# Four layers of cross attention and feed-forward on eight cores: A1's keys prepared in A0 and F0, and F0's quantization chunks moved

## The chip, the cores and the metric

The kernel runs on the 8 cores of one Trainium2 chip. Each core works alone on two of the 16 batches (256 tokens) and there is no traffic between cores. The metric is device microseconds of the slowest core; a run's time is one execution, and a kernel's time is the median of its runs.

## The reference

`x` is 16 x 128 x 256, the context `ctx` 16 x 128 x 64, all in float32. Four times over, a cross attention on the layer-normed `x` is added to `x` and then a feed-forward on the layer-normed `x`:

```python
x = x + _L0_xattn_ref(_layernorm(x), ctx, ctx, Wc, bc)          # A0: 16 heads of 16
x = x + _L0_ffn_ref(_layernorm(x), ...)                         # F0: 8 experts of 176, top 2, and a shared one of 352
x = x + _L1_xattn_ref(_layernorm(x), ctx, ctx)                  # A1: 32 heads of 8, 8 groups
x = x + _L1_ffn_ref(_layernorm(x), ...)                         # F1: 32 experts of 128, top 8 of 4 groups
x = x + _L2_xattn_ref(_layernorm(x), ctx, Wq, Wkv_expand, Wout) # A2: own keys and values, causal
x = x + _L2_ffn_ref(_layernorm(x), w_gate_up, w_proj)           # F2: weights quantized to -1, 0, 1 times a group's mean
x = x + _L3_xattn_ref(_layernorm(x), ctx, ctx)                  # A3: like A1
x = x + _L3_ffn_ref(_layernorm(x), ...)                         # F3: like F0, with sigmoid scores
```

A0, A1 and A3 take `ctx` itself as keys and values. F2's weights are quantized in groups of 64: the scale is the mean of the absolute values of the group, and each weight becomes the nearest of -1, 0 and 1 (in scales).

## The kernel before

Each engine has a program written out by hand, and semaphores tie them together. The stages run in the order A0, F0, A1, F1, A2, F2, A3, F3. A float32 operand of a product is used as a high part (rounded to fp32r) and a low part (what is left), so one product is three matmuls.

**F0's blocks.** The feed-forward walks over blocks of 128 hidden units, 14 in F0. For block i, PE does gate and up (L1465, L1467), a product that spreads the routing weights to the units (L1482), and, two or more blocks late, the down product (L1508; the last ones L1535). ScalarE does SIL (L784) behind the gate, VectorE multiplies gate and up into AV (L1114) and weighs AV by the routing weight (L1121). The spreading products share the bank B4, so the one of block i waits for the weighing of block i-1. A block takes about 2.4 us of PE where nothing waits.

**The weights' pipeline.** SP loads the gate and up weights of a block into WS (L390, four buffers, each waits for the low part of four blocks earlier) and its down weights into WD (L396, eight buffers, each waits for the down product of eight blocks earlier). ScalarE makes the high part WH (L654) as soon as a down product has freed the buffer, POOL the low part WL (L531, two instructions to a block). SP's queue is in order: a load that stands late in its program is issued late.

**A1's keys.** VectorE lays the context out in KU (keys(), L884 to L887, four instructions), PE turns it in four transposes into a bank (L1271), and ScalarE copies it into KS1 in four strips (L666). Before the change VectorE does this in F0 at block 8, PE and ScalarE at block 9 (KEYS1_AT, in the bank B5, which the quantization of F0 uses too). ScalarE waits for PE's transposes ahead of the first strip.

**F2's weights** are quantized in 12 chunks of 512 columns beside other stages; three of them, 0 to 2, in F0. A chunk goes through six steps: Qa, ScalarE takes the absolute value QU of the raw chunk QA (L708); one block later Qg, its sign QG (L711), and Qs, PE's group sum (L1328) and VectorE's scaled copy QS of it (L1038); two blocks later Qd, VectorE's QD and QM (L1042, L1045); three later Qr, its QS and QM (L1048, L1051); four later Qo, the product WQ (L1055). QUANT_AT gives the block of a chunk's Qa: 3, 6 and 9 before. QA has two buffers: SP loads chunks 0 and 1 ahead of F0, and chunk c from 2 on where its own loop over the weights reaches an index that is tied to the block at which chunk c-2 begins, `before` being c-2:

```python
if before < TQ_F0:
    after = QUANT_AT[F0][0][before] + 3 + AHEAD + RAW
```

with AHEAD = 5 and RAW = 4. A chunk's steps stand in each engine's program behind that block's own work, and SIL of the next block stands behind Qa on ScalarE.

Of the kernel before, what the change touches and what calls it, by code (L numbers as in the profile page):

```python
# [204 lines left out]

FIRST_TILE_EARLY = ("F1", "F3")

KEYS1_AT = 9
HOUSE_AT = 5
MASKS_AT = (10, 12)  # L210
KEYS2_AT = 4
# [13 lines left out]

QUANT_AT = {F0: (range(3, 3 + 3 * TQ_F0, 3), 0), F1: ((7, 11, 15, 19, 23, 26, 29), TQ_F0 + TQ_A1)}

QUANT_STEPS = (("Qa", 0), ("Qg", 1), ("Qs", 1), ("Qd", 2), ("Qr", 3), ("Qo", 4))  # L230

# [7 lines left out]
def build(nc, x, ctx, lw, bias_c, bias_r, bias_g, wb, qw, out):  # L239
    stack = ExitStack()  # L240
    with stack:
# [407 lines left out]
        def _(act):  # L649
# [7 lines left out]
                act.wait_ge(S.ld_lw, 16)  # L657
                nc.scalar.copy(LW[:, 0, LW_PARTS[part]], LWRAW[:, LW_PARTS[part]]).then_inc(S.lwh, 1)

            def keys(name, bank):  # L660
                a = ATT[name]
                act.wait_ge(S.kt, key_index(name) + 1)
                act.wait_ge(S.pad, key_index(name) + 1)
                for g in range(a.ng):
                    row = slice(g * a.slot, g * a.slot + a.rows + 1)
                    last = nc.scalar.copy(KS1[name][row, :, bass.ts(g, P)],  # L666
                                          bank[row].rearrange("p (n k) -> p n k", n=UNITS))
                last.then_inc(S.k2, 1)

            def first_silu():  # L670

# [107 lines left out]
            def experts(f):  # L779
                def silu(i):  # L780
                    n = f.step + i
                    act.wait_ge(S.gate, n + 1)
                    ge(act, S.mul, n - 2)
                    nc.scalar.activation(SIL[:, n % 3], B[n % 2][:, 0:T], ACT.Silu).then_inc(S.sil, 1)  # L784

                def hidden_high(i):
                    n = f.step + i
                    act.wait_ge(S.mul, n + 1)
                    ge(act, S.ss, i - 1)
                    nc.scalar.activation(SQ[:, i % 2], AV[:, n % HELD], ACT.Square).then_inc(S.sq, 1)  # L790
                    ge(act, S.dn, n - 2)
                    nc.scalar.copy(AH[:, n % 3], AV[:, n % HELD]).then_inc(S.ah, 1)

                def token_weights():
                    turned = 1 if f is F0 else 2
                    act.wait_ge(S.wtt, turned)
                    nc.scalar.copy(WT[:], B[4][:, 0:T]).then_inc(S.wtk, 1)

                for i in range(f.n):
                    silu(i)  # L800
                    if f is F0 and SPLIT_IN_WC + i < RING:
                        split_high(SPLIT_IN_WC + i)
                    if f is F2:
                        if i >= 1:
                            hidden_high(i - 1)
                        continue
                    for b in downs_of_step(f, i - 1):
                        if f.w + b + RING < NW:
                            split_high(f.w + b + RING)
                    if weighed(f) and i == TURN_AT:  # L810
                        token_weights()
                    if f is F0 and i == KEYS1_AT:
                        keys("A1", B[5])
                    if f is F0 and i in MASKS_AT:
                        rounded_mask(MASKS_AT.index(i))
                    for stage, c in quant_stages(f, i):
                        quant(stage, c)
                    if f is F1:
                        own_keys(i - KEYS2_AT)
                if f is F2:  # L820
                    hidden_high(f.n - 1)
# [32 lines left out]
        def _(dve):  # L854
# [202 lines left out]
            def attention(a, to_stats=None, before=None):  # L1057
                if not a.own_kv:
                    dve.wait_ge(S.qpad, a.index + 1)
                    for n in range(2):  # L1060
                        queries(a, n)
                if before is not None:
                    finish(before, 1, a.stats)
                on = a.index // 2 * UNITS
                for stage, n, s in ORDER[a.name]:
                    u0, q0 = a.unit + n, a.step + n * a.ng
                    if stage == "F":
                        dve.wait_ge(S.f, q0 + s + 1)
                        maxima = slots(QX[:, n], a)[:, :, :, a.rows]
                        jn = 4 // a.ng  # L1070
                        of_step = B[s % 2][:].rearrange("p (j g k) -> p j g k", j=jn, g=a.ng)
                        maxima = maxima[:, s * jn:(s + 1) * jn]
                        nc.vector.tensor_reduce(maxima, of_step, AX, ALU.max).then_inc(S.mx, 1)  # L1073
                        if n < 2 and s == a.ng - 1:
                            queries(a, n + 2)
                    if stage == "O":
                        b, cols = n // 2, bass.ts(n % 2, P)
                        if a.to_x and n == 2:
                            dve.wait_ge(S.qhi, a.unit + 2)
                            normalise(to_stats, 0, slice(0, D), S.ln_xn)  # L1080
                        dve.wait_ge(S.tb, u0 + 1)
                        bank = B[4 + TURNED[a.name].index(("O", n)) % 2]
                        got = bank[:, 0:a.ng * P].rearrange("p (g j c) -> p g j c", g=a.ng, j=4)
                        rd = RD[:, n % 2, 0:4 * a.ng].rearrange("p (g j) -> p g j", j=4)
                        nc.vector.reciprocal(rd, got[:, :, :, a.d]).then_inc(S.rd, 1)
                        dve.wait_ge(S.rd, u0 + 1)
                        dst = ON[:, n % 2] if a.to_x else AO[:, b, cols]
                        done = nc.vector.tensor_tensor(dst.rearrange("p (g j d) -> p g j d", g=a.ng, j=4), got[:, :, :, 0:a.d],
                                                       rd.unsqueeze(3).to_broadcast([P, a.ng, 4, a.d]), ALU.mult)
                        if a.to_x:  # L1090
                            done.then_inc(S.on, 1)
                            dve.wait_ge(S.on, on + n + 1)
                            done = nc.vector.tensor_tensor(X[:, b, cols], X[:, b, cols], ON[:, n % 2], ALU.add)
                        done.then_inc(S.o, 1)
                        if a.to_x and n % 2:
                            dve.wait_ge(S.o, u0 + 1)
                            stats(to_stats, b)
                    if stage == "Qs":
                        quant("Qs", n, B[4 + TURNED[a.name].index(("Qs", n)) % 2])
                    if stage == "Qk":  # L1100
                        for part in ("Qd", "Qr", "Qo"):
                            quant(part, n)
# [5 lines left out]
            def experts(f, to_stats=None):  # L1108
# [45 lines left out]
                for i in range(f.n):  # L1154
                    late = [b for b in BETWEEN[i] if b < i] if weighed(f) else []
                    for b in late:
                        weigh(b)
                    mul(i)
                    if weighed(f):
                        for b in BETWEEN[i] + AFTER[i]:  # L1160
                            if b not in late:
                                weigh(b)
                        if i == 0:
                            route(2)
                    if f is F2 and i >= 1:
                        low(i - 1)
                    if f is F1:
                        if i < 4:
                            route(i + 2)
                        if i >= LAG + 1:  # L1170
                            add(i - LAG - 1)
                        if i == KEYS2_AT:
                            own_keys()
                    if f is F0 and i == KEYS1_AT - 1:
                        keys("A1")
                    for stage, c in quant_stages(f, i):
                        if stage in ("Qs", "Qd", "Qr", "Qo"):
                            quant(stage, c, B[5 if f is F0 else 6], True)
# [77 lines left out]
        def _(pe):  # L1256
# [177 lines left out]
            def experts(name):  # L1434
# [110 lines left out]
                for i in range(f.n + behind):  # L1545
# [14 lines left out]
                    if weighed(f) and i == TURN_AT:  # L1560
                        weights_turned()
                    if f is F0 and i == KEYS1_AT:
                        ge(pe, S.q_s, sum(1 for j in QUANT_AT[F0][0] if j + 1 < KEYS1_AT))
                        keys("A1", B[5])
                    for stage, c in quant_stages(f, i):
                        if stage == "Qs":
                            if f is F0 and i >= KEYS1_AT:
                                pe.wait_ge(S.k2, 2)
                            elif f is F0:
                                pe.wait_ge(S.re, 1)  # L1570
                            else:
                                pe.wait_ge(S.kv_out, NT)
                            ge(pe, S.q_s, c)
                            quant(c, B[5 if f is F0 else 6])
# [98 lines left out]
```

## Time and profile before

| | us |
|---|---|
| median of 3 runs | 324.51 |
| lowest and highest run | 324.3 and 339.58 |
| the profiled execution | 325.9 |
| its span, core 4 (the slowest) | 324.1 |
| spans of the eight cores | 321.3 to 324.1 |

| engine | busy us | share of the span |
|---|---|---|
| PE | 301.5 | 93% |
| PE's weight loads | 249.5 | 77% |
| VectorE (DVE) | 204.3 | 63% |
| ScalarE (ACT) | 161.0 | 50% |
| GpSimd (POOL) | 134.6 | 42% |

The shares are means over the whole program; a stage can have another limit. F0 lies between about 33 and 73 us of the span. The span is measured from the first to the last instruction; the time of an execution also has what lies around it. Times in rows are microseconds from the span's start.

### The profile page before, as it was taken

To read this page: it belongs to the slowest core of one execution; us is meant where nothing else is said; L and a number is where in the kernel's file an instruction comes from. 1 tells how busy PE (TensorE), PEld (TensorE's weight loads), DVE (VectorE), ACT (ScalarE), POOL (GpSimd) and SP (SyncE) were. 2 spreads that over 40 slices of the span, in tenths; PEclk is the share of its full clock that TensorE was granted. 3 is DMA by queue.
4 is the path that set the end of the run, shared out by engine and by line. 5 is a ranking of instruction groups with operands and counts; after the bars stand their busy time and mean duration, and the time that the engine had idled before them with its cause. 6 is when DMAs were issued, how large, how long until landed. Compare 5 with 4: busy or idle time off the path is not lost.

```text
span 324.1 us, 6284 instructions; the slowest of 8 cores (321.3 to 324.1 us)
## 1 busy us (share of the span) xinstructions
PE 301.5 (93%) x2140; PEld 249.5 (77%) x2140; DVE 204.3 (63%) x528; ACT 161.0 (50%) x339; POOL 134.6 (42%) x219
## 2 busy tenths in 40 slices
PE   6798999899999999999999985989999989999996
PEld 4657989785556898999999974867799655589895
DVE  5636656798754463988899986464654875453233
ACT  3695454752774335456655422366256277533310
POOL 4095998791131044977665651031102131103510
PEclk9999799999999799999999998799999999999999
DMA  6571466964120025588777780000000022003200
GB/s 145 179 162 52 117 130 170 228 139 114 48 79 4 3 71 141 141 212 197 184 183 193 207 216 17 0 2 0 2 1 3 0 71 60 2 0 97 68 0 32
DMA packets 21038, 29.76 MB, mean 92 GB/s; under 512 B 2832, under 2 KB 11408, under 8 KB 20880
## 3 DMA queue, kind: packets, MB, share of 16 engines
q1 hardware_dynamic: 21008, 29.37, 35.3%
q8 instruction: 17, 0.28, 0.4%
q14 instruction: 13, 0.11, 0.1%
HBM read 29.10 MB, written 0.26 MB: 91 GB/s over the span
## 4 chain that ended last, share of the span: by engine, by line
PE 73%; DVE 9%; ACT 6%; issue 5%; DMA 3%; POOL 2%; SPq 0%; DVEq 0%; ACTq 0%; POOLq 0%
PE B L1465 16%; PE B L1506 8%; PE B L1467 8%; PE B L1265 5%; PE B L1377 4%; PE B L1508 4%; PE B L1362 4%; PE B L1353 4%; PE B L1340 3%; PE B L1462 2%; PE B L1410 2%; DMA QA<-qw 2%; DVE QX L1073 2%; PE B L1535 1%; DMA X<-x 1%
## 5 line engine op out<-in xcount | busy, mean ns | idle before, releaser
L531 POOL TENSOR_TENSOR WL<-WS,WH 128x256 fp32r<-128x256 f32 x124 | 89.6, 747 | 86.0 <-ACT WH L654 85.7
L1465 PE MATMUL B<-XT,WH 128*128 128x256 f32 x496 | 111.5, 305 | 0.0
L1465 PEld LDWEIGHTS B<-XT,WH 128*128 128x128 f32 x496 | 84.1, 195 | 2.1 <-issue 0.4
L1467 PE MATMUL B<-XT,WL 128*128 128x256 f32 x248 | 65.8, 287 | 0.0
L784 ACT ACTIVATE SIL<-B 128x256 f32<-128x256 f32 x70 | 27.0, 385 | 75.8 <-PE B L1465 73.0
L1114 DVE TENSOR_TENSOR AV<-B,SIL 128x256 f32<-128x256 f32 x70 | 29.4, 421 | 39.4 <-PE B L1465 33.6
L1467 PEld LDWEIGHTS B<-XT,WL 128*128 128x128 f32 x248 | 48.5, 195 | 1.1
L1073 DVE TENSOR_REDUCE QX<-B 128x4 fp32r<-128x512 f32 x48 | 31.6, 688 | 18.4 <-PE B L1353 17.7
L654 ACT CAST WH<-WS 128x512 fp32r<-128x512 f32 x62 | 37.7, 616 | 0.3 <-DMA WS<-wb 0.3
L1506 PE MATMUL B<-WD,AV 128*128 128x256 f32 x136 | 35.0, 379 | 1.2 <-DVE X L1141 1.2
L734 ACT ACTIVATE EX<-B 128x512 f32<-128x512 f32 x48 | 29.1, 607 | 13.9 <-PE B L1362 8.4
L1265 PE MATMUL B<-KS_A,IDENTR 128*128 128x512 f32 (+1 forms) x124 | 34.3, 398 | 0.0
L467 POOL TENSOR_TENSOR RS<-VE,HALF 128x1 f32<-128x1 f32 x16 | 9.1, 566 | 52.0 <-DVE VE L870 52.0
L1506 PEld LDWEIGHTS B<-WD,AV 128*128 128x128 f32 x136 | 23.3, 189 | 3.8 <-issue 1.0
L1141 DVE SCALAR_TENSOR_TENSOR X<-B,WGT,X 128x256 f32<-128x256 f32 x60 | 26.0, 474 | 0.0
L1265 PEld LDWEIGHTS B<-KS_A,IDENTR 128*128 128x128 f32 x124 | 21.5, 193 | 3.6 <-issue 0.8
L1340 PE MATMUL B<-IDENT,QX 128*128 128x128 f32 x128 | 20.2, 284 | 2.8 <-ACT KS_A L666 1.4
L1508 PE MATMUL B<-WD,AV 128*128 128x256 f32 x88 | 21.9, 379 | 0.0
L1377 PE MATMUL B<-EX,VU_A 128*32 128x128 f32 x384 | 20.4, 285 | 0.7 <-ACT EX L734 0.7
L1362 PE MATMUL B<-QXT,KS_A 128*128 128x512 f32 x40 | 19.7, 492 | 1.0 <-ACT QXT L730 1.0
L1340 PEld LDWEIGHTS B<-IDENT,QX 128*128 128x128 f32 x128 | 15.6, 145 | 6.3 <-DVE QX L1073 2.0
L1353 PE MATMUL B<-KS_A,QXT 128*128 128x512 f32 (+1 forms) x48 | 16.6, 399 | 1.6 <-ACT QXT L723 0.6
(195 smaller groups left out, 464.0 us busy)
## 6 DMA issues: line engine op xcount, KB each, us to landing
WS<-wb SPq DMA_DIRECT2D x62, 256.0 KB, 3.4
WD<-wb SPq DMA_DIRECT2D x62, 128.0 KB, 3.4
QA<-qw SPq DMA_DIRECT2D x12, 256.0 KB, 4.4
LWRAW<-lw SPq DMA_DIRECT2D x1, 1072.0 KB, 10.1
X<-x SPq DMA_DIRECT2D x2, 128.0 KB, 3.0
out<-X SPq DMA_DIRECT2D x2, 128.0 KB, 1.8
BC<-bias_c SPq DMA_DIRECT2D x1, 128.0 KB, 9.9
CTX<-ctx SPq DMA_DIRECT2D x1, 64.0 KB, 2.7
```

Source lines behind the costliest of these rows:

```text
L531: last = nc.gpsimd.tensor_tensor(WL[:, idx % RING, cols], WS[:, idx % RAW, cols], WH[:, idx % RING, cols].bitcast(F32), ALU.subtract)
L654: nc.scalar.copy(WH[:, idx % RING], WS[:, idx % RAW]).then_inc(S.whi, 1)
L1073: nc.vector.tensor_reduce(maxima, of_step, AX, ALU.max).then_inc(S.mx, 1)
L1265: nc.tensor.matmul(bank[:, 0:of.shape[1]], by, of, start=True, stop=True)
L1340: last = nc.tensor.transpose(bank[:, tokens(j)], QX[:, n, tokens(j)].bitcast(F32), IDENT[:])
L1353: last = nc.tensor.matmul(B[s % 2][:, bass.ts(i, w)], QXT1[:, n % 2, tokens(j)], keys, start=not a.own_kv, stop=True, skip_group_check=a.o ...
L1362: last = nc.tensor.matmul(B[2 + s % 2][:], KS1[a.keys][:, n, tokens(s)], QXT2[:, n % 2], start=True, stop=True)
L1377: last = nc.tensor.matmul(B[6 + n % 2][bass.ts(j, STRIP), tokens(s)], values_of, EX[:, (q0 + s) % 4, tokens(j)], start=True, stop=True, sk ...
L1465: last = nc.tensor.matmul(bank[:, 0:T], WH[:, k, at], x, start=first, stop=final)
L1467: nc.tensor.matmul(bank[:, 0:T], WL[:, k, at], x, start=False, stop=False)
L1506: last = nc.tensor.matmul(B[4 + n % 2][:, bass.ts(t, D)], hidden, WD[:, idx % RING], start=True, stop=True)
L1508: last = nc.tensor.matmul(B[6 + t][:, 0:D], hidden, WD[:, idx % RING], start=i == 0, stop=i == f.n - 1)
```

## The change

VectorE's keys("A1") moves from F0's block 8 into A0, behind the first two blocks of queries and ahead of the first maximum. PE's four transposes move from behind block 9 to behind block 2 (KEYS1_AT is 2), and now wait for the router's scores in B5 to have been read (S.re) and not for the group sums. ScalarE copies one strip at each of the blocks 2 to 5, not four at block 9. F0's chunks begin at blocks 5, 7 and 9, and their group sums wait for the last strip (S.k2). The formula for SP's loads is not touched, but it reads the table of the chunks.

```diff
-KEYS1_AT = 9
+KEYS1_AT = 2
-QUANT_AT = {F0: (range(3, 3 + 3 * TQ_F0, 3), 0), F1: ((7, 11, 15, 19, 23, 26, 29), TQ_F0 + TQ_A1)}
+QUANT_AT = {F0: ((5, 7, 9), 0), F1: ((7, 11, 15, 19, 23, 26, 29), TQ_F0 + TQ_A1)}
...
-            def keys(name, bank):
+            def keys(name, bank, *strips):
...
-                for g in range(a.ng):
+                for g in strips or range(a.ng):
...
-                last.then_inc(S.k2, 1)
+                    if g == a.ng - 1:
+                        last.then_inc(S.k2, 1)
...
-                    if f is F0 and i == KEYS1_AT:
-                        keys("A1", B[5])
+                    if f is F0 and 0 <= i - KEYS1_AT < ATT["A1"].ng:
+                        keys("A1", B[5], i - KEYS1_AT)
...
+                if a.index == 0:
+                    keys("A1")
...
-                    if f is F0 and i == KEYS1_AT - 1:
-                        keys("A1")
...
                     if f is F0 and i == KEYS1_AT:
-                        ge(pe, S.q_s, sum(1 for j in QUANT_AT[F0][0] if j + 1 < KEYS1_AT))
+                        pe.wait_ge(S.re, 1)
                         keys("A1", B[5])
...
-                            if f is F0 and i >= KEYS1_AT:
+                            if f is F0:
                                 pe.wait_ge(S.k2, 2)
-                            elif f is F0:
-                                pe.wait_ge(S.re, 1)
```

The order of the instructions on three engines shows it. First ScalarE at F0's blocks 8 to 10, before: SIL of block 8 comes first, KS_A is A1's keys, QU and QG belong to chunk 2, and a wait for ld_q0 is one for SP's load.

```order
L784 ACTIVATE SIL<-B 128x256 [waits mul,gate]
L654 CAST WH<-WS 128x512 [waits dn,w0]
L654 CAST WH<-WS 128x512 [waits dn,w1]
L784 ACTIVATE SIL<-B 128x256 [waits mul,gate]
L654 CAST WH<-WS 128x512 [waits dn,w2]
L666 CAST KS_A<-B 25x4x128 [waits pad,kt]
L666 CAST KS_A<-B 25x4x128 x3
L708 ACTIVATE QU<-QA 128x512 [waits q_r,q_m,ld_q0]
L784 ACTIVATE SIL<-B 128x256 [waits mul,gate]
```

and the same place after the change (QG is now chunk 1's):

```order
L785 ACTIVATE SIL<-B 128x256 [waits mul,gate]
L654 CAST WH<-WS 128x512 [waits dn,w0]
L654 CAST WH<-WS 128x512 [waits dn,w1]
L712 ACTIVATE QG<-QA 128x512
L785 ACTIVATE SIL<-B 128x256 [waits mul,gate]
L654 CAST WH<-WS 128x512 [waits dn,w2]
L709 ACTIVATE QU<-QA 128x512 [waits q_r,q_m,ld_q0]
L785 ACTIVATE SIL<-B 128x256 [waits mul,gate]
```

The four strips are gone from this place, and QU of chunk 2 stands directly behind block 9's WH, ahead of SIL of block 10 as before.

SP's queue before, from the WD that is issued at 55.13 us on; QA is the load of chunk 2:

```order
L396 DMA WD<-wb 128x256 [waits dn]
L400 DMA QA<-qw 128x512 [waits q_g]
L390 DMA WS<-wb 128x512 [waits wlo]
L396 DMA WD<-wb 128x256 [waits dn]
L390 DMA WS<-wb 128x512 [waits wlo]
L396 DMA WD<-wb 128x256 [waits dn]
```

and after the change:

```order
L396 DMA WD<-wb 128x256 [waits dn]
L390 DMA WS<-wb 128x512 [waits wlo]
L396 DMA WD<-wb 128x256 [waits dn]
L390 DMA WS<-wb 128x512 [waits wlo]
L396 DMA WD<-wb 128x256 [waits dn]
L400 DMA QA<-qw 128x512 [waits q_g]
```

The load of chunk 2 stands behind two more pairs of weights.

VectorE from block 10's QS (chunk 2) on, before:

```order
L1038 TENSOR_SCALAR QS<-B 128x512 [waits q_k,q_sum]
L1055 TENSOR_TENSOR WQ<-QM,QG 128x512 [waits q_g,q_k]
L1114 TENSOR_TENSOR AV<-B,SIL 128x256 [waits dn,sil,gu]
L1121 TENSOR_TENSOR AV<-B,AV 128x256 [waits wb,mul]
L1042 TENSOR_TENSOR QD<-QS,QU 128x512 [waits q_s]
```

and after the change:

```order
L1039 TENSOR_SCALAR QS<-B 128x512 [waits q_k,q_sum]
L1049 TENSOR_TENSOR QS<-QU,QD 128x512
L1052 TENSOR_TENSOR QM<-QM,QS 128x512 [waits q_m,q_r]
L1117 TENSOR_TENSOR AV<-B,SIL 128x256 [waits dn,sil,gu]
L1124 TENSOR_TENSOR AV<-B,AV 128x256 [waits wb,mul]
L1043 TENSOR_TENSOR QD<-QS,QU 128x512 [waits q_s]
L1046 TENSOR_TENSOR QM<-QD,QU 128x512 [waits q_out,q_d]
L1056 TENSOR_TENSOR WQ<-QM,QG 128x512 [waits q_g,q_k]
```

Chunk 1's QS and QM have moved from block 9 to block 10, and its WQ from block 10 to block 11.

## Rows read from the trace of the kernel before

**Rows 1.** The page, its head.
```profile
span 324.1 us, 6284 instructions; the slowest of 8 cores (321.3 to 324.1 us)
```
**Rows 2.** The chain of waits, 30 to 76 us: start, us, what.
```profile
55.61 6.61 DMA QA<-qw
...
64.84 0.64 DVE WQ L1055
...
71.36 1.99 PE B L1535 x8
...
75.47 0.63 PE B L1340 x4
```
**Rows 3.** Timeline, PE and ScalarE, 48 to 63 us: start, us, instruction, idle before.
```profile
48.11 0.39 PE L1482 MATMUL B<-WT,SEL 128*128 128x256 f32 x1 [0.45 <-DVE AV L1121]
...
58.60 0.60 PE L1271 MATMUL B<-IDENT,KU 128*128 128x128 f32 x4
...
59.24 2.35 ACT L666 CAST KS_A<-B 25x512 fp32r<-25x512 f32 x4 [1.24 <-PE B L1271]
...
62.24 0.63 ACT L708 ACTIVATE QU<-QA 128x512 bf16<-128x512 f32 x1 [0.65 <-DMA QA<-qw]
...
63.01 0.38 PE L1328 MATMUL B<-QU,GROUP 128*128 128x512 bf16 x1 [0.78 <-ACT QU L708]
```
**Rows 4.** Timeline, VectorE: keys of A0, the first maximum, keys of A1.
```profile
4.06 0.17 DVE L884 MEMSET KU<- 128x128 f32 x1 [0.27 <-DMA CTX<-ctx]
...
4.47 0.29 DVE L887 TENSOR_TENSOR KU<-CTX,KU 128x128 fp32r<-128x128 f32 x1
...
10.13 0.69 DVE L1073 TENSOR_REDUCE QX<-B 128x4 fp32r<-128x512 f32 x1 [1.97 <-PE B L1353]
...
57.36 0.73 DVE L887 TENSOR_TENSOR KU<-CTX,KU 128x128 fp32r<-128x128 f32 x1
```
**Rows 5.** Timeline, POOL, SP's queue and ScalarE, 51 to 60 us.
```profile
51.94 2.79 POOL L531 TENSOR_TENSOR WL<-WS,WH 128x256 fp32r<-128x256 f32 x4 [1.12 <-ACT WH L654]
...
55.77 2.91 POOL L531 TENSOR_TENSOR WL<-WS,WH 128x256 fp32r<-128x256 f32 x4
...
55.13 0.43 SPq L396 DMA_DIRECT2D WD<-wb  x1
55.61 1.10 SPq L400 DMA_DIRECT2D QA<-qw  x1
...
59.07 0.44 SPq L396 DMA_DIRECT2D WD<-wb  x1
...
57.39 0.61 ACT L654 CAST WH<-WS 128x512 fp32r<-128x512 f32 x1
```
**Rows 6.** DMA issues: all QA (core 4); core 2's at 56.44; WD at 59.07.
```profile
DMA to landing us min/median/max: 3.1/4.4/6.6
...
QA<-qw SPq DMA_DIRECT2D x1, 256.0 KB, 4.1
...
WD<-wb SPq DMA_DIRECT2D x1, 128.0 KB, 5.1
```
**Rows 7.** Timeline, VectorE: QS and QM of chunk 1, then QS of chunk 2.
```profile
60.12 0.42 DVE L1048 TENSOR_TENSOR QS<-QU,QD 128x512 bf16<-128x512 bf16 x1
...
60.58 0.84 DVE L1051 TENSOR_TENSOR QM<-QM,QS 128x512 bf16<-128x512 bf16 x1
...
68.75 0.88 DVE L1048 TENSOR_TENSOR QS<-QU,QD 128x512 bf16<-128x512 bf16 x1
```
**Rows 8.** Windows: stretch, us, busy (count) of each engine, granted clock, DMA, GB/s.
```profile
60.00:66.00 6.00, 4.75 (x30) 4.01 (x30) 3.99 (x8) 4.91 (x10) 4.17 (x6) 1.00 0.85 199
66.00:73.00 7.00, 6.70 (x44) 5.93 (x43) 6.79 (x13) 3.79 (x7) 6.22 (x12) 1.00 0.69 143
...
196.00:200.00 4.00, 1.71 (x11) 1.16 (x10) 2.88 (x10) 0.73 (x2) 0.88 (x2) 1.00 0.01 4
200.00:207.00 7.00, 6.01 (x24) 5.54 (x24) 2.87 (x8) 3.52 (x8) 0.00 (x0) 0.52 0.00 0
```

## The prediction

> **What bounds the kernel now.** I read the page first: the span is 324.1 us on the slowest core [rows 1], core 4, whose trace all rows are of unless they say otherwise. The profiled execution took 325.9 us, so 1.8 us lie around the span; the median of the runs shown is 324.5 us, 1.4 us lower. The sum below is made against 325.9 and carried to the median by taking that 1.4 off.
>
> The change touches A0's start and F0, so next I read the chain of waits of F0 (30 to 76 us) [rows 2]. The reader is to see that its second half is not PE's. From 55.61 to 62.21 the chain lies on the load of the third quantization chunk (QA), and from 64.84 to the last downs at 71.36 on VectorE: the steps of chunks 1 and 2 (QS, QD, QM, WQ) between the products and weighings of AV, with hardly an idle gap. PE itself is idle 0.78 us ahead of 63.01 behind ScalarE's QU, which had waited 0.65 us for the load, and 0.45 us ahead of 48.11 for VectorE's weighing [rows 3].
>
> **The keys in A0.** VectorE's four instructions of keys("A1") go ahead of its first maximum. There it sits idle 1.97 us; the like instructions for A0 ran from 4.06 to 4.76, 0.70 us, and the last of them took 0.29 us there and 0.73 in F0 [rows 4], so that all four stretched alike would be 1.8 us. Either fits, so this costs 0.
>
> **Turning and copying.** PE's four transposes cost 0.60 us [rows 3] and stand behind block 2 instead of block 9; PE is back to back in both places, so block 3 begins 0.5 us later. The group sum of chunk 0 leaves block 4 and comes back behind block 6 (0). Chunk 0's QD and QM leave block 5, where they delayed a weighing: that PE wait of 0.45 us goes [rows 3]. So block 7 begins where it did, to 0.1 us. ScalarE's strips of 0.59 us (2.35 us for four, [rows 3]) lie one to a block where it waits for PE's gate, and cost 0. At block 9 the removal gives PE its 0.6 us back and frees VectorE of the keys (0.7 to 1.8 us), which ends most of a wait like that at 48.11. I get some 0.9 us by the end of block 10, if nothing else is late.
>
> **What is late next: the load of chunk 2.** SP's table puts that load at F0's first quantization block + 12. That block moves from 3 to 5, so the load stands behind the weights 17 and not 15. They wait for POOL's low parts of blocks 12 and 13, which POOL works off back to back from 55.77 to 58.68, whatever VectorE does, since that work begins with the high parts of block 7 [rows 5]. The load was issued at 55.61; now it comes 0.48 us behind the WD issue of 59.07, at 59.55. But QU of chunk 2 stays at block 9, and ScalarE, rid of the keys, comes to it at 58.0, directly behind the WH of 57.39. Behind it in ScalarE's queue stand SIL of block 10 and WH, and PE's group sum behind block 10 waits for QU: PE and VectorE both run dry.
>
> When it lands: this load took 6.6 us on core 4 and 4.1 on core 2 (the extremes of the eight cores), loads of QA anywhere 3.1 at least, and the WD issued at 59.07 took 5.1 [rows 6]. I take 5.0, the nearest row (a busy queue at the same moment): landed at 64.55 against 62.2, that is +2.3 us. Bounds: 3.1 gives +0.4, 6.6 gives +3.9. All of it is on the path, as QU to the group sum is the same 0.77 us in both (62.24 to 63.01), and the 0.9 us gained before it only makes the wait longer. The Trainium skill (DMA: Bandwidth & Descriptors, Queues, rings and completion order) says that each DMA engine consumes its descriptors in ring order. By that rule the bytes up to this load are what they were up to the WD of 59.07, which landed at 64.2: +2.0 instead of +2.3.
>
> **VectorE's chain.** From 64.84 on it had the steps of chunks 1 and 2 to do. Now chunk 1's QS/QM pair stands at block 10 behind the new wait, not at block 9 ahead of it, and its WQ at block 11; per block, 10 has QS(sum), QS, QM, then 11 has QD, QM, WQ, and 12 and 13 are as they were. What moves in behind the wait is therefore QS and QM of chunk 1, which ran from 60.12 to 61.42 [rows 7]: +1.3 us. Both short (0.42 each) would be 0.8, and the pair that began with 0.88 us took 1.8 [rows 7]; less 0.3 us that PE's own pace might leave, the bounds are +0.5 and +1.8. They stand on the chain, since VectorE is busy 6.79 of the 7 us from 66 to 73 [rows 8]. QD and QM of chunk 1 and WQ of chunk 0, new at block 9, lie in the wait for the load and cost 0; without that wait they would cost some 0.6 us, as in (b). The trace shows the stretching in the keys: 0.29 us alone and 0.73 beside a busy POOL [rows 4]. The Trainium skill (GPSIMD Engine Reference, Key points) says that GpSimd and VectorE share SBUF interfaces, with contention where a VectorE instruction has two inputs in SBUF. By that rule the moved pair, which now falls beside POOL's split of the late blocks, takes the long form: 1.8 instead of 1.3, and the sum is 4.6 instead of 4.1.
>
> **The clock.** PE will have nothing to do from 61.2 (last down of block 8) to 65.4, 4.2 us. In the stretch 196 to 200 PE was busy 1.71 of 4 us, and the 7 us behind it were granted 0.52, that is 1.2 GHz; 4.75 busy of 6 us in 60 to 66 was followed by full clock, 2.4 GHz [rows 8]. So a stretch at 1.2 GHz is likely, in part while PE is idle. Where 2 us of it meet work, 1.0 us of PE work is lost, but the VectorE chain covers about half: +0.5. Bounds 0 (clock stays) and +1.7 (7 us low, 3.4 us lost, half covered).
>
> **The sum.** 2.3 + 1.3 + 0.5 = 4.1 us later at the end of F0; everything behind it is PE's chain in the same order and moves along. 325.9 + 4.1 = 330.0 for a profiled execution, 328.6 us for the median of runs: 1.3% slower, which is less than the 2% (6.5 us) that a measurement of this kernel tells from no change. Its own range is 326.5 to 331.
>
> **Rivals.** (a) The load lands early. For: SP has less in the queue ahead of it then, and 3.1 us occurs. Against: the DMA engines are 0.85 busy from 60 to 66 [rows 8]. Then only 0.4 us of wait and VectorE's 1.3 us are left and the clock stays: 324.5 + 1.7 = 326.2. (b) The other side: faster. If the load landed by 61.7, within 2.1 us of its issue, ScalarE would have QU when PE needs it. The idle 0.78 us and two waits of 0.4 us for weighings would go, 1.6 us; VectorE's fuller blocks 9 to 11 take back 0.6 where they run in short forms: 323.5. It decides from a landing at 61.7, and no load of QA was that quick. (c) The low clock lasts the whole of the last three blocks and the load takes 6.6 us: 3.9 + 1.3 + 1.7 = 6.9, 331.4, slower by over 2%. (d) The change moves nothing that counts: the later load finds POOL and so SP ahead of their old times by 2 us or more, and gains and losses cancel, 324.5. Against it: POOL's rows from 55.77 are gapless.
>
> **How the numbers follow.** Forecast 0.62; (a) 0.16; (b) 0.08; (c) 0.07; (d) 0.07. Only (c) lies over 2%, and barely: slower 0.06. Faster by over 2% would be 318.0, which needs gains that no row shows: 0.01. The rest, 0.93, is within 2%. The range 325.0 to 331.2 leaves out (b), (d) and the top of (c).
>
> **What would show it.** In the profile after: the third QA issue near 59.5 and landing past 63; ScalarE's QU at block 9 idle before it for 5 us or more on the DMA; PE idle 3 to 5 us ahead of a group sum near 61 to 65; VectorE without a gap from there to the last downs, with QS/QM of chunk 1 behind the wait; A1's first transposes of queries at 79 to 80 instead of 75.47 [rows 2]. The keys in A0 should show as 0.7 us in VectorE's gap at 8.2, and PE's wait of 0.45 us at 48.1 should be gone. I am wrong if SP issues the load before 58, if it lands before 62, or if PE's idle time at that group sum is under 1 us.

## The result, and the profile after

The kernel after takes 329.44 us (median of four runs, 328.86 to 330.02) against 324.40 us for the kernel before beside it. The ratio is 1.0153, with an interval of 1.0136 to 1.0171: 1.5% slower, less than 2% and clear of no change. A second measurement with other runs (the last experiment) gave 1.0144. The forecast for the median was 328.6 us, 0.8 us too low and within its range; the profiled execution took 330.02 us against the 330.0 forecast for it. Every ratio here is against runs of the kernel before taken beside it (median 324.40 us here, 324.71 to 325.01 beside the experiments) and leaves out the executions in the slower state, in which the cores of one die show a lower clock whatever the kernel (such as the one of 339.58 us of the kernel before); the medians in us keep them.

The list of cores comes first (span, mean granted clock). [Rows 1] had 321.3 to 324.1 us.

```profile
core 4: 327.1 us, clock 0.969
core 5: 323.3 us, clock 0.984
...
core 7: 328.1 us, clock 0.969
```

The cores with the lowest mean clock are the longest. The two whose clock is as before are the shortest, core 5 and, with 324.0 us, core 2. That is the first hint that the clock is part of the price. All rows below are of core 4, as those before were, unless they say otherwise.

The chain of waits of the kernel after, 30 to 80 us (start, us, what), answers to [rows 2]:

```profile
39.40 0.44 PE B L1272 x4
...
55.53 3.12 POOL WL L531 x4
58.67 0.33 SPq L390
59.04 0.43 SPq L396
59.52 4.38 DMA QA<-qw
63.93 0.64 ACT QU L709
64.70 0.59 PE B L1329
66.14 0.43 PE B L1466 x2
67.63 0.43 PE B L1466 x2
68.06 1.71 PE B L1509 x4
...
74.95 1.99 PE B L1536 x8
76.94 1.87 PE B L1266 x8
78.90 0.63 PE B L1341 x4
```

Two things are to be seen. The late load stands in the chain as one unbroken path, POOL's low parts, SP's two issues of weights, the load, QU, the group sum. POOL's piece is at 55.53 where [rows 5] had it at 55.77, so nothing that SP waits for has moved, only what SP does behind it. And behind it, where [rows 2] had VectorE's WQ, QD and QS, there now stands PE, with four matmuls of L1509 in 1.71 us that took 0.86 before. A1's first transposes begin at 78.90, not at 75.47.

The timeline of the kernel after, ScalarE and PE (start, us, instruction, idle before), answers to [rows 3]:

```profile
39.23 0.60 PE L1272 MATMUL B<-IDENT,KU 128*128 128x128 f32 x4
...
63.93 0.63 ACT L709 ACTIVATE QU<-QA 128x512 bf16<-128x512 f32 x1 [6.03 <-DMA QA<-qw]
64.70 0.59 PE L1329 MATMUL B<-QU,GROUP 128*128 128x512 bf16 x1 [3.85 <-ACT QU L709]
```

ScalarE waits 6.03 us for the load where it waited 0.65, and PE 3.85 us for ScalarE where it waited 0.78. The four transposes of the keys cost the same 0.60 us at their new place.

The windows (stretch, us, busy time and count of PE, PEld, VectorE, ScalarE and POOL, granted clock, DMA share, GB/s), first of the kernel after, then of the kernel before in the same stretches:

```profile
60.00:64.00 4.00, 0.85 (x4) 0.39 (x3) 0.78 (x1) 0.07 (x1) 2.25 (x3) 0.92 0.83 207
64.00:71.00 7.00, 6.30 (x28) 5.93 (x29) 4.85 (x10) 3.50 (x8) 4.57 (x6) 0.56 0.51 130
...
64.00:80.00 16.00, 15.10 (x75) 13.04 (x75) 11.69 (x29) 7.79 (x16) 9.31 (x15) 0.81 0.51 148
```

```profile
60.00:64.00 4.00, 2.95 (x18) 2.38 (x18) 1.99 (x5) 3.30 (x7) 2.17 (x4) 1.00 0.91 218
64.00:71.00 7.00, 6.80 (x46) 6.10 (x45) 6.83 (x13) 4.59 (x10) 6.86 (x9) 1.00 0.70 167
```

PE does nearly nothing in the four microseconds of the wait. In the next seven it is granted 0.56 of full speed, mostly 1.2 GHz, and though busy for 6.30 of them it gets through 28 matmuls where it got through 46. VectorE, busy 6.83 of 7 before, is busy 4.85: it is no longer the bound. Its timeline behind the wait (before, [rows 7] and [rows 8]):

```profile
66.32 0.80 DVE L1049 TENSOR_TENSOR QS<-QU,QD 128x512 bf16<-128x512 bf16 x1
67.15 0.43 DVE L1052 TENSOR_TENSOR QM<-QM,QS 128x512 bf16<-128x512 bf16 x1
68.10 0.43 DVE L1117 TENSOR_TENSOR AV<-B,SIL 128x256 f32<-128x256 f32 x1 [0.52 <-PE B L1466]
...
71.61 0.42 DVE L1117 TENSOR_TENSOR AV<-B,SIL 128x256 f32<-128x256 f32 x1 [1.18 <-PE B L1466]
```

The moved pair is there, behind the wait, in 0.80 and 0.43 us. But behind it stand gaps of 0.52 and 1.18 us that PE ends.

In A0 the keys of A1 lie in VectorE's gap as forecast, from 7.55 on (before, A1's were at 57.36, [rows 4]). The first maxima, two in one row, begin at 9.54, not at 10.13. That is no gain of the change: the second half of `x` was ready 0.6 us earlier in this execution, and from the last step of the normalization to the first maximum it is 2.0 us in both kernels, so the keys cost nothing there:

```profile
7.96 0.29 DVE L888 TENSOR_TENSOR KU<-CTX,KU 128x128 fp32r<-128x128 f32 x1
...
9.54 1.29 DVE L1076 TENSOR_REDUCE QX<-B 128x4 fp32r<-128x512 f32 x2 [1.29 <-PE B L1354]
```

To split the loss, I use three marks that the profile of every kernel has on each core: the issue of the third QA load, the start of QU of chunk 2, and the start of the eight 128x512 matmuls that keep the clock behind F0's last downs (73.01 in the kernel before on core 4), called the end of F0 below. Read off the timelines of all eight cores, medians in us:

```
kernel                          load issue   QU      end of F0   QU to end, by core
before                          55.8         61.55   72.32       10.76 to 10.78
after                           59.7         63.78   76.51       11.47 to 12.87
```

The end of F0 is 4.2 us later, against the 4.1 forecast. The two profiled executions differ by 4.1 us as well (330.02 and 325.9), so this place accounts for the whole of their difference; the medians of the runs are 5.0 us apart, because the profiled execution lies 1.5 us above the median in the kernel before and 0.6 in the kernel after. One profile is one execution, though: in the last experiment, the same kernel once more, the marks are 59.12, 63.39 and 75.82, and QU to the end takes 11.77 to 12.73. The two medians of the end of F0 are 0.7 us apart, so smaller differences of that mark between kernels say little; the stretch from QU to the end is the finer mark, as it agrees to 0.03 us over the eight cores of the kernel before and of two kernels below.

Of the 4.2 us, 2.2 come before QU and 1.8 behind it (12.61 in the median for 10.77; medians do not add up exactly), and the experiments are about what each is made of.

### The profile page after: what moved, and what is told of

Read it like the earlier page. It is cut to its first block, busy times and chain, and to the rows that moved or that the text cites. A ratio compares the mean times of both kernels' runs of the same rounds, so it can differ in the third digit from the quotient of the medians.

```text
span 328.1 us, 6287 instructions; the slowest of 8 cores (323.3 to 328.1 us)
## 1 busy us (share of the span) xinstructions
PE 304.1 (93%) x2140; PEld 251.9 (77%) x2140; DVE 202.6 (62%) x528; ACT 161.8 (49%) x339; POOL 135.5 (41%) x219
## 4 chain that ended last, share of the span: by engine, by line
PE 76%; DVE 8%; ACT 6%; issue 4%; POOL 3%; DMA 3%; SPq 0%; DVEq 0%; ACTq 0%; POOLq 0%
PE B L1466 17%; PE B L1468 9%; PE B L1507 8%; PE B L1266 5%; PE B L1509 5%; PE B L1378 4%; PE B L1363 4%; PE B L1354 4%; PE B L1341 3%; PE B L1463 2%; PE B L1411 2%; POOL WL L531 2%; DVE QX L1076 2%; DMA QA<-qw 1%; DMA X<-x 1%
## 5 line engine op out<-in xcount | busy, mean ns | idle before, releaser
L1466 PE MATMUL B<-XT,WH 128*128 128x256 f32 x496 | 113.4, 309 | 0.0
L1466 PEld LDWEIGHTS B<-XT,WH 128*128 128x128 f32 x496 | 85.6, 199 | 2.3 <-issue 0.4
L1468 PE MATMUL B<-XT,WL 128*128 128x256 f32 x248 | 66.9, 290 | 0.0
L1468 PEld LDWEIGHTS B<-XT,WL 128*128 128x128 f32 x248 | 49.3, 199 | 1.1
L1507 PE MATMUL B<-WD,AV 128*128 128x256 f32 x136 | 35.0, 379 | 1.2 <-DVE X L1144 1.2
L1509 PE MATMUL B<-WD,AV 128*128 128x256 f32 x88 | 22.8, 390 | 0.0
```

The costliest lines, as they stand in the source:

```text
L1466: last = nc.tensor.matmul(bank[:, 0:T], WH[:, k, at], x, start=first, stop=final)
L1468: nc.tensor.matmul(bank[:, 0:T], WL[:, k, at], x, start=False, stop=False)
L1507: last = nc.tensor.matmul(B[4 + n % 2][:, bass.ts(t, D)], hidden, WD[:, idx % RING], start=True, stop=True)
L1509: last = nc.tensor.matmul(B[6 + t][:, 0:D], hidden, WD[:, idx % RING], start=i == 0, stop=i == f.n - 1)
```

## The experiments

Theory: the loss is one late load (SP's queue holds it behind the weights 17 and not 15), with what hangs on it: PE's idle time, behind that the low clock and VectorE's fuller queue. Rival 1: the loss is in the moved chunks and keys themselves. Rival 2: the low clock alone makes most of it. Rival 3: the pair of steps that VectorE has to do behind the wait (QS and QM of chunk 1) does.

**The load put back.** The kernel after, with the quantization loads behind the weights that they stood behind before.

```diff
-                        after = QUANT_AT[F0][0][before] + 3 + AHEAD + RAW
+                        after = (15, 18, 21)[before]
```

> The changed kernel with SP's load of chunk 2 back behind the weights 15 (and those of chunks 3 and 4 behind 18 and 21), nothing else. Theory A (the late load is the cause, with the 1.2 GHz stretch that its idle time brings): the load is issued near 55.6 us and lands by 60 to 62.2, PE's idle time at the group sum of chunk 2 is under 1.2 us, no stretch of 1.2 GHz follows, and the time is 323.5 to 325, all 5 us gone. Rival B (the crowding of VectorE's chunk steps in blocks 9 to 11 costs 1.3 us by itself): 325.3 to 326.5. Rival C (turning the keys at block 2 costs PE): block 7 begins later than before and the time stays above 326.5.

Measured: 325.94 us, ratio 1.0003 (0.9968 to 1.0037). The issue is at 55.5 to 58.0, QU at 59.1 to 63.1, the end of F0 at 72.07 in the median. On core 4, and then QU on core 5:

```profile
55.51 0.43 SPq L400 DMA_DIRECT2D QA<-qw  x1
...
59.83 0.63 ACT L709 ACTIVATE QU<-QA 128x512 bf16<-128x512 f32 x1 [2.36 <-DVE QM L1046]
...
61.27 0.63 ACT L709 ACTIVATE QU<-QA 128x512 bf16<-128x512 f32 x1 [4.36 <-DMA QA<-qw]
```

On core 4 the load had landed when ScalarE could start; the other seven cores still waited 1.7 to 4.4 us for it, and PE up to 1.7 us at the group sum, more than the 1.2 expected. But the loss is gone: with everything else of the change in place 0 to 1.2 us of the 5 are left at most, by the interval. (The median of 325.94 us lies in the range of the expectation's rival B, but the kernel before had 325.01 beside it, not 324.4.) Rival 1 is out as the main cause: the position of one load in SP's queue is what the change costs. The kernel with the load still earlier (below) has the same moved chunks and keys and is even faster than the kernel before.

**The load late, alone.** The kernel before, with its loads behind the weights that they stand behind after.

```diff
-                        after = QUANT_AT[F0][0][before] + 3 + AHEAD + RAW
+                        after = (17, 19, 21)[before]
```

> The kernel before, with only SP's loads of chunks 2 and 3 moved to where the change puts them (behind the weights 17 and 19). Keys and chunks stay. Theory A: the load lands near 64 to 65, ScalarE waits 2.4 to 3 us for it behind the keys' strips, PE is idle some 3 us, a stretch of 1.2 GHz may follow: 326.8 to 329.3, most of the change's loss without the rest of the change. Rival B (half of the loss is the chunks' new blocks): 326.3 to 327.2. Rival C (the load is covered by something else): 324 to 325.

Measured: 329.81 us, ratio 1.0119 (1.0070 to 1.0168). The issue is at 59.2 to 60.9, QU at 64.1 to 65.6, the end at 76.30 in the median. The late load costs between half and all of what the change costs, by its interval, with no chunk, key or strip moved. It is also a test of the clock, as its cores differ. Windows of cores 2 and 4 of this kernel, in this order:

```profile
66.00:73.00 7.00, 6.80 (x47) 6.10 (x45) 6.83 (x12) 4.60 (x10) 6.87 (x9) 1.00 0.56 131
...
66.00:73.00 7.00, 6.80 (x37) 6.13 (x37) 5.42 (x11) 3.38 (x8) 5.60 (x8) 0.76 0.50 105
```

Core 2 kept its clock, and from QU to the end of F0 it took 10.78 us, as the kernel before does; core 4 fell, did 37 matmuls for core 2's 47, and took 12.21. A late load by itself moves the work behind it and stretches nothing; what stretches is PE.

**The clock kept.** The kernel after, with 16 matmuls that nobody reads ahead of chunk 2's group sum, so that PE isn't idle while it waits.

```diff
                             ge(pe, S.q_s, c)
+                            if f is F0 and c == 2:
+                                keep_clock(16, B[5], IDENTR[:], KS1["A1"][:, 0])
                             quant(c, B[5 if f is F0 else 6])
```

> The changed kernel, with 16 idle matmuls of 512 columns into B5 ahead of chunk 2's group sum, so that PE is busy while it waits for the late load; the load stays late. They are results that nobody reads. Theory A (after the wait the clock at 1.2 GHz sets the last blocks of F0): the granted clock stays near 1.00 from 64 to 72, and 1.2 to 2 us come back: 327.2 to 328.3. Rival B (VectorE's moved pair is the bound behind the wait, as predicted, and the clock costs 0.5): only 0.3 to 0.7 us come back, 328.7 to 329.2, and VectorE runs without a gap of more than 0.2 us from the end of the wait to the last downs.

Measured: 328.99 us, ratio 1.0108 (1.0079 to 1.0138). The windows of core 4:

```profile
60.00:64.00 4.00, 4.00 (x21) 3.31 (x20) 1.04 (x1) 0.00 (x0) 2.52 (x3) 1.00 0.90 195
64.00:71.00 7.00, 6.80 (x44) 5.79 (x43) 5.64 (x12) 4.66 (x10) 5.31 (x7) 1.00 0.52 137
```

The granted clock is 1.00 from 60 to 73 us on every core, and QU to the end of F0 takes 10.89 to 10.92 us on all eight, not 11.47 to 12.87. The low clock is thus worth 1.7 us there (12.61 in the median less 10.91), and 1.2 to 1.5 us of the whole kernel by the ratios, whose intervals overlap. (The median of 328.99 us alone would lie in the range of the expectation's rival B; it too stands beside a kernel before of 325.01.) Rival 2 is out as the main cause: 3.5 us of the loss stay. (In this profile QU itself is at 64.37 in the median, 0.6 later than in the kernel after.) VectorE is back to back now. From its timeline:

```profile
66.59 0.81 DVE L1049 TENSOR_TENSOR QS<-QU,QD 128x512 bf16<-128x512 bf16 x1
67.44 0.42 DVE L1052 TENSOR_TENSOR QM<-QM,QS 128x512 bf16<-128x512 bf16 x1
...
68.57 0.42 DVE L1043 TENSOR_TENSOR QD<-QS,QU 128x512 bf16<-128x512 bf16 x1
...
69.80 0.68 DVE L1056 TENSOR_TENSOR WQ<-QM,QG 128x512 fp32r<-128x512 bf16 x1
...
72.18 0.42 DVE L1052 TENSOR_TENSOR QM<-QM,QS 128x512 bf16<-128x512 bf16 x1
```

**The clock kept and the pair ahead of the wait.** As the last, with the chunks at 3, 6 and 9 again, so that chunk 1's QS and QM come before the late load; the strips go two to a block at blocks 2 and 3.

```diff
-QUANT_AT = {F0: ((5, 7, 9), 0)
+QUANT_AT = {F0: ((3, 6, 9), 0)
...
-                        after = QUANT_AT[F0][0][before] + 3 + AHEAD + RAW
+                        after = (17, 19, 21)[before]
...
-                    if f is F0 and 0 <= i - KEYS1_AT < ATT["A1"].ng:
-                        keys("A1", B[5], i - KEYS1_AT)
+                    if f is F0 and 0 <= i - KEYS1_AT < 2:
+                        keys("A1", B[5], 2 * (i - KEYS1_AT), 2 * (i - KEYS1_AT) + 1)
```

> As e2_keep_clock (late load, idle matmuls into B5 that nobody reads, so that the clock holds), but with the chunks at 3, 6 and 9 again and the keys' strips two at block 2 and two at block 3, so that QS and QM of chunk 1 stand ahead of the wait for the load and not behind it. Theory of the prediction (the pair on VectorE's chain costs 1.3 us): from the start of chunk 2's QU to the end of F0's last downs 1.3 us less than in e2_keep_clock, and 324.4 x 1.0108 - 1.3 = 326.6 us. Theory A (VectorE's steps behind the wait add up to nearly the same in both, as the others run in shorter forms there): 0.1 to 0.4 us less in that stretch, and 1.010 of before, within its noise of e2.

Measured: 328.58 us, ratio 1.0115 (1.0084 to 1.0146). The ratio can't tell it from the last kernel. The marks can: QU to the end of F0 is 10.63 to 10.64 us on all eight cores, against 10.89 to 10.92. So the pair behind the wait is worth 0.27 us and not 1.3, and rival 3 is out. On core 4 VectorE is gapless behind the wait in both kernels. Its timeline here says where the rest went:

```profile
67.66 1.08 DVE L1056 TENSOR_TENSOR WQ<-QM,QG 128x512 fp32r<-128x512 bf16 x1
...
69.45 0.61 DVE L1043 TENSOR_TENSOR QD<-QS,QU 128x512 bf16<-128x512 bf16 x1
...
72.57 0.85 DVE L1052 TENSOR_TENSOR QM<-QM,QS 128x512 bf16<-128x512 bf16 x1
```

Without the pair, the other steps of chunks 1 and 2 take 4.95 us on VectorE (QS 0.68, WQ 1.08, QD 0.61, QM 0.85, QS 0.88 and QM 0.85), as in the kernel before. With it, they take 4.01 (QS 0.68, QD 0.42, QM 0.85, WQ 0.68, QS 0.96 and QM 0.42) and the pair 1.23 more: 5.24 in all, 0.29 us more. The last WQ is left out, as it takes 1.1 us in both. The pair did cost what the prediction gave it; the steps beside it got most of that back by running in their short forms. Why they did is not shown.

**The chunks alone.** The kernel before, with its chunks at 5, 7 and 9 and the keys where they were; the load goes late by the same formula.

```diff
-QUANT_AT = {F0: (range(3, 3 + 3 * TQ_F0, 3), 0)
+QUANT_AT = {F0: ((5, 7, 9), 0)
```

> Only the chunks moved to blocks 5, 7 and 9, with SP's formula as it is, so that the load of chunk 2 is late; keys as before. Theory A (the load and the clock are all of the loss, the keys' move gives back little behind the wait): as the late load alone (1.012 of before) or up to 0.5% above, 328 to 331. Rival B (the chunk steps crowd VectorE in blocks 9 to 11 beside the keys' instructions at block 8): above 331, with VectorE gapless ahead of the wait and weighings late there.

Measured: 328.97 us, ratio 1.0109 (1.0073 to 1.0145): the issue at 58.3 to 59.4, QU at 62.82 in the median, the end of F0 at 75.16. On the two cores that kept their clock (0 and 2), QU to the end is 11.03 and 11.05 us, 0.27 more than before: once more the price of the pair. This half of the change, with the load that it makes late, carries half to nearly all of the loss by its interval.

**The keys alone.** The other half: keys in A0, turned behind block 2 and copied two strips a block, with chunks and loads as before, made from the kernel after.

```diff
-QUANT_AT = {F0: ((5, 7, 9), 0)
+QUANT_AT = {F0: ((3, 6, 9), 0)
...
-                        after = QUANT_AT[F0][0][before] + 3 + AHEAD + RAW
+                        after = (15, 18, 21)[before]
...
-                    if f is F0 and 0 <= i - KEYS1_AT < ATT["A1"].ng:
-                        keys("A1", B[5], i - KEYS1_AT)
+                    if f is F0 and 0 <= i - KEYS1_AT < 2:
+                        keys("A1", B[5], 2 * (i - KEYS1_AT), 2 * (i - KEYS1_AT) + 1)
```

> Only the keys moved: laid out in A0, turned behind block 2, two strips at block 2 and two at block 3 (so that chunk 0's group sum behind block 4 does not wait); the chunks at 3, 6 and 9 and SP's loads as in the kernel before. Theory A (the load of chunk 2 bounds the gain of the keys): ScalarE reaches QU of chunk 2 near 58 and waits for the load until 60 to 62, so only the cores whose load lands early gain: 323.3 to 324.6, 0 to 1 us faster than before. Rival B (freeing blocks 8 and 9 of the keys is worth its 1.6 us wherever the load lands): 322.5 to 323.3. Rival C (the keys at block 2 delay the early blocks as much as they free later): as before, 324.5 to 325.5.

Measured: 325.54 us, ratio 1.0023 (0.9986 to 1.0060). In the profile the end of F0 comes at 71.23 in the median, 1.1 us before the old one, near the 0.9 that the prediction gave to moving the keys away from block 9, but not far above the 0.7 by which two executions of one kernel differ there. The ratio shows none of it. Inconclusive: either the gain is given back behind F0, or it lies within the interval, which reaches to 0.5 us faster.

**The load early.** The kernel after, with the load of the third chunk (chunk 2) behind the weights 13; the loads of chunks 3 and 4 stand where they stood in the kernel before.

```diff
-                        after = QUANT_AT[F0][0][before] + 3 + AHEAD + RAW
+                        after = (13, 18, 21)[before]
```

> The changed kernel with chunk 2's load behind the weights 13, in the stretch around 50 us where the DMA queue runs empty (chunks 3 and 4 behind 18 and 21). Theory A: it lands by 55, ScalarE never waits for it, PE has no idle time at the group sum, and the time is below the kernel before: 322.3 to 323.8. Rival B (VectorE's crowded blocks 9 to 11 then set the pace): as before or up to 1 us above, 324 to 325.5, with weighings late in blocks 10 to 12.

Measured: 323.72 us, ratio 0.9950 (0.9917 to 0.9982): faster than both kernels, by a little that the interval does tell from nothing. On core 4:

```profile
48.80 0.43 SPq L400 DMA_DIRECT2D QA<-qw  x1
...
57.99 0.63 ACT L709 ACTIVATE QU<-QA 128x512 bf16<-128x512 f32 x1
...
60.20 0.38 PE L1329 MATMUL B<-QU,GROUP 128*128 128x512 bf16 x1
...
70.19 2.22 PE L1266 MATMUL B<-KS_A,IDENTR 128*128 128x512 f32 x8
```

ScalarE has QU long before PE asks, no idle time is left at the group sum, and F0 ends at 70.47 in the median, 1.9 us before the old one. Against the first experiment only this load has moved.

**The same early load in three others.** The kernel with the keys alone, the kernel before itself, and the kernel after with chunks at 4, 6 and 9 (the second piece of the diff is for that one alone).

```diff
-                        after = QUANT_AT[F0][0][before] + 3 + AHEAD + RAW
+                        after = (13, 18, 21)[before]
...
-QUANT_AT = {F0: ((5, 7, 9), 0)
+QUANT_AT = {F0: ((4, 6, 9), 0)
```

> As e5_keys_alone, with chunk 2's load behind the weights 13. Theory A: with the load gone from the path the keys' move shows in full, 322.5 to 323.5, and the chunks at 3, 6 and 9 are no worse than those at 5, 7 and 9 with the same load (e6_after_load_13: 0.995 of before). Rival B (the new spacing of the chunks is what takes the weighing's wait of 0.45 us away): 0.4 us or more above e6_after_load_13, with PE's wait near 48 us there again and not in e6.

> The kernel before with only chunk 2's load moved behind the weights 13. Theory A (in the kernel before the load costs the slowest cores 0.3 to 0.8 us): 0.3 to 0.8 us faster than before on those, so within 0.25% of before, and ScalarE no longer waits ahead of QU. Rival B (ScalarE is late there through the keys anyway): no difference at all, as the strips end at 61.6 and the load lands at 60 to 62.2. If e6 is faster than before by much more than this kernel is, the rest of e6's gain belongs to the keys and chunks.

> The changed kernel with chunk 2's load behind the weights 13 (as e6_after_load_13) and chunk 0 and 1 one block earlier, at 4, 6 and 9. Theory A (with the load in time VectorE's blocks 9 to 11 are what is left, and chunk 0's WQ and chunk 1's QD and QM no longer fall together at block 9): 0.2 to 0.8 us below e6 (0.995 of before), 321.8 to 323. Rival B (the weighing at 48 us waits again behind chunk 0's QD and QM, now at block 6): as e6 or 0.3 us above.

Measured, in this order: 324.14 us, 0.9970 (0.9930 to 1.0010); 324.46 us, 1.0008 (0.9968 to 1.0048); 323.46 us, 0.9967 (0.9950 to 0.9984). The ends of F0 are at 71.07, 71.79 and 70.65. An early load alone does nothing for the kernel before, whose QU stands behind the keys in ScalarE's queue anyway. With the keys out of the way F0 ends 0.7 us earlier (71.07 for 71.79), and with the chunks moved as well 0.4 to 0.6 more; neither is more than the repeat of one kernel differed by, and the ratios of the three overlap. One thing the rows do tell apart: PE's wait for a weighing near 48 us, of 0.3 us or more, is on every core of the two kernels with the keys moved and the chunks at 3, 6 and 9, as in the kernel before, and on no core of the kernels with chunks at 5, 7 and 9 or at 4, 6 and 9, the one with the chunks moved alone included. Here it is on core 4, with the keys moved and chunks at 3, 6 and 9:

```profile
48.82 0.39 PE L1483 MATMUL B<-WT,SEL 128*128 128x256 f32 x1 [0.33 <-DVE AV L1124]
```

So it is the chunks' move, not the keys', that takes this wait away. Chunks at 4, 6 and 9 are no better than at 5, 7 and 9, by intervals that overlap, where 0.2 to 0.8 us had been expected.

**The change once more,** as it is.

> The change itself once more, beside the two others on the same chip, for the comparison with more rounds. Theory A: 1.013 to 1.017 of before as measured, and again 2 us behind the wait where the clock is at 1.2 GHz, more on cores whose low stretch is longer. Rival (the first comparison caught a bad state): below 1.010.

Measured: 329.23 us, ratio 1.0144 (1.0107 to 1.0180). QU to the end of F0 takes 12.50 us in the median, 1.7 more than before, where the first profile had 1.8.

## Why the prediction was right in its sum, and wrong in two of its terms

In the order of its steps:

- **What bounds the kernel** held: the chain of [rows 2] named the load of chunk 2 and VectorE, and the load is what the change hit.
- **The keys in A0, turning and copying** held. The keys lie in VectorE's gap, the transposes cost 0.60 us, and PE's wait of 0.45 us at 48.11 [rows 3] is in no core of the kernel after. The experiments put that down to the chunks, as the prediction did. Of the 0.9 us foreseen from block 9 the profiles show 0.7 to 1.1 us, which is hardly more than a repeat differs by, so this gain is likely and not shown; in the kernel after the longer wait would have swallowed it, as said.
- **The load of chunk 2** held nearly to the digit in its place: issue at 59.52 for 59.55. The latency was 4.4 us on core 4, not 5.0, and QU came at 63.93. That is +1.7 on core 4, from whose rows the term of 2.3 was taken; over eight cores QU was 2.2 us later in the median, and 1.8 in the repeat. By the ring-order rule of the Trainium skill (DMA: Bandwidth & Descriptors, Queues, rings and completion order) the term was +2.0, so the runs can't choose between it and the nearest row.
- **VectorE's chain** is the step that failed. The term was +1.3 us, bounds 0.5 to 1.8, and it measured 0.27 against the kernel with the pair ahead (0.14 against the kernel before), under its low bound. The pair itself took 0.80 and 0.43 us as forecast; but I added it to a chain whose other steps I held at their old durations, and those fell by 0.94 us, as more of them ran at 0.42 and 0.68. The long forms expected by the rule of the Trainium skill on shared SBUF interfaces (GPSIMD Engine Reference, Key points) came in half of the pair: 1.2 us, not 1.8, and here the measurement decides. The claim that VectorE would be gapless to the last downs was wrong as well: its gaps of 0.52 and 1.18 us wait for PE.
- **The clock** was right in kind and mis-sized. The term was +0.5: 2 us at 1.2 GHz were to meet work, 1.0 us lost, half of it covered by VectorE's chain. It measured 1.7 us, the top of the bounds given. What was too short was the low stretch that I reckoned with. Core 4 was granted 0.81 from 64 to 80 us, which is 3.0 us of full clock lost, or about 6 us at 1.2 GHz, and its QU to the end of F0 took 1.8 us more than with the clock kept. Over the eight cores the same working gives 1.3 to 3.4 us lost for 0.6 to 2.0 us of time, a share of 0.4 to 0.7 (an estimate, as it leaves out what was low before 64). So the half that was to be covered came out near the mark.
- **The sum**: 2.3 + 1.3 + 0.5 = 4.1 forecast, 4.2 at the end of F0 by the medians of the cores (3.6 on core 4 alone, 3.5 by the medians of the repeat), 4.1 between the profiled executions, 5.0 between the medians of the runs. Its last two terms were 1.8 together and are 1.8 measured (12.61 less 10.77), because their errors, -1.0 to -1.2 and +1.2, cancel. That is luck and no merit of the working. The step from a profiled execution to the median missed too: 1.4 us were taken off, and 0.6 was right for the kernel after. That is the 0.8 us by which 328.6 lies below 329.44.
- **The rivals**: none happened whole. The load landed early nowhere; the nearest to rival (a) is core 5, with its load issued first and its clock back soonest. Of rival (c) the one half came, a clock term of 1.7 us, without the load of 6.6 us.
- **The signs** named for the profile came, but for VectorE without a gap, and for A1's first transposes, at 78.90 just ahead of the 79 to 80 named.

Core 5 and core 1 of the kernel after are an experiment that nobody had to make. Their loads landed at the same time; the rows are QU and the two windows behind it of core 1, then of core 5:

```profile
62.70 0.63 ACT L709 ACTIVATE QU<-QA 128x512 bf16<-128x512 f32 x1 [5.52 <-DMA QA<-qw]
...
64.00:68.00 4.00, 4.00 (x19) 3.73 (x17) 3.38 (x8) 2.05 (x5) 3.81 (x6) 0.50 0.34 101
68.00:72.00 4.00, 4.00 (x26) 3.81 (x25) 2.52 (x7) 1.41 (x3) 2.04 (x3) 0.82 0.60 166
```

```profile
62.60 0.63 ACT L709 ACTIVATE QU<-QA 128x512 bf16<-128x512 f32 x1 [5.88 <-DMA QA<-qw]
...
64.00:68.00 4.00, 4.00 (x23) 3.90 (x23) 3.46 (x8) 1.96 (x5) 3.91 (x6) 0.70 0.31 101
68.00:72.00 4.00, 4.00 (x30) 3.75 (x29) 3.56 (x9) 2.74 (x6) 2.71 (x4) 1.00 0.69 171
```

PE was idle for 3.0 and 3.1 us. Core 1 stayed at 1.2 GHz for all of 64 to 68 and a part of the next four, core 5 was back by 68, and F0 ended at 75.57 on the one and 74.07 on the other. After the same wait the clock makes a difference of 1.5 us from core to core, so a forecast of this term can only be a range; a sum for the slowest core should take it from the upper half.

## What to carry to other kernels

When a step is moved, look for the things whose place is derived from its place by a formula, a load in an in-order queue above all: here one index, two weights later, cost 5 us, and an index of its own turned the same change into a gain of 0.5% (0.2 to 0.8 by the interval). A wait of 3 to 4 us on the critical engine cost more than its length here, as the low clock behind it took another 0.6 to 2.0 us by making that engine the bound. And what is added to a chain on VectorE should not be priced with its neighbours held fixed: here their durations shifted with it.

## What was not expected of the hardware

- The low clock behind the same idle time differs from core to core of one execution: QU to the end of F0 took 11.47 us on core 5 and 12.87 on core 1, and in the kernel with the load late alone cores 2 and 3 kept 1.00 throughout after PE had waited 2.58 and 2.88 us at the group sum, while cores 5 and 7 fell after 2.77.
- VectorE's 128x512 bf16 steps run in 0.42 or about 0.85 us, and WQ in 0.68 or 1.1, in one and the same place of two kernels. With POOL busy for 6.24 of the 7 us from 66 to 73 in the kernel with the pair ahead and for 6.48 in the one with the pair behind, POOL's busy share is no guide to which. What decides it stays open.
- The third load of QA took 3.6 to 4.5 us from its issue to the start of QU in the kernel after, whatever the issue, and 4.0 to 4.7 us in the repeat; the 6.6 us of [rows 6] came back in no core of either.
- The slowest core of the kernel with the early load had lost its time elsewhere: 324.0 us at a mean clock of 0.974, where the seven others took 319.6 to 320.9. What costs that core its clock stays open too.
